# Deformable sampling on 32-row matmuls: padded rows first, pieces by rows, rows summed by identity matmuls, weights in uneven runs

## The diff under test

- `img_rows` is written straight from `x` in two halves, ahead of `xhat`, and no longer copied from `xhat`.
- The pieces go by rows instead of by groups; nine of them run, then the first half of the offset convolution, then the last three, then the second half. The taps are turned and summed in two parts (11 and 21 rows).
- `wx` is made in three runs of 256, 512 and 256 positions.
- A group's sampling matmul uses its own 32 rows of `wx` and of the image instead of all 128.
- The last sum over three rows is done by three accumulating identity matmuls, which replace VectorE's reduction and the transpose. GpSimd folds seven blocks from twelve to six, VectorE the eighth; VectorE folds all from six to three.

```diff
--- before.py
+++ after.py
@@ -597,7 +597,8 @@
 PIECES = [(y, min(PIECE, H - y)) for y in range(0, H, PIECE)]
 TILE_ROWS = P // W
 WARM_ROWS, WARM_OFFSETS, WARM_TAIL = 7, 8, (3, 4)
-THREE_POOL = (1, 3, 5)
+X_RUNS = (slice(0, 2 * P), slice(2 * P, 6 * P), slice(6 * P, N))
+ROWS_FIRST = H // 2 - SIDE
 WINDOW = TILE_ROWS + 2 * OFF_SCALE
 ROWS_SUMMED = WINDOW // 4
 
@@ -631,7 +632,6 @@
         weighed = [sb(f"weighed{i}", [P, WINDOW, GROUPS, GROUP_DIM]) for i in range(2)]
         six = [sb(f"six{i}", [P, WINDOW // 2, GROUPS, GROUP_DIM]) for i in range(2)]
         three = [sb(f"three{i}", [P, ROWS_SUMMED, GROUPS, GROUP_DIM]) for i in range(2)]
-        kv_t = [sb(f"kv_t{i}", [P, C]) for i in range(2)]
         front = ps("front", [P, HALVES, BANK])
         samples = [ps(f"samples{i}", [P, 2, BANK]) for i in range(2)]
         kv_ps = [ps(f"kv_ps{i}", [P, BANK]) for i in range(2)]
@@ -639,7 +639,7 @@
         names = ("rows_ready", "xhat_ready", "piece_done", "piece_act", "piece_dve", "u_done", "u_out", "u_turned",
                  "off_done", "tanh_done", "pos_link", "pos_done", "diag_done", "xs_done", "ys_done", "tanh_loaded", "gap_done", "wx_link",
                  "wx_done", "wy_link", "wy_done", "quads_in", "img_done", "sampled", "weighed_done", "six_done",
-                 "three_done", "kv_t_done", "kv_turned", "kv_out")
+                 "three_done", "kv_turned", "kv_out")
         S = {n: sems(f"{tag}_{n}") for n in names}
         q = Parts(f"{tag}_q", bufs["parts"][0], lambda h: samples[0][:, h, :], q_scale, sems)
 
@@ -647,8 +647,12 @@
         k_runs = [slice(a * P, b * P) for a, b in zip((0, *K_TILES), K_TILES)]
         k_from = [front[:, 0, :], front[:, 1, 0:k_runs[1].stop - BANK], samples[1][:, 0, 0:P]]
         k = Parts(f"{tag}_k", bufs["parts"][1], lambda h: k_from[h], 1.0, sems, k_runs)
-        ALL_PIECES = [(g, y, n) for g in range(GROUPS) for y, n in PIECES]
+        ALL_PIECES = [(g, y, n) for y, n in PIECES for g in range(GROUPS)]
+        PIECES_FIRST = GROUPS * sum(y < H // 2 for y, _ in PIECES)
         BANKS = 4
+
+        def xs_of(i):
+            return front[:, i % 2, 0:X_RUNS[i].stop - X_RUNS[i].start]
 
         def piece_bank(k):
             return samples[k % BANKS // 2][:, k % 2, :]
@@ -664,20 +668,23 @@
 
             norm.tensor(pe, kv_ps[0][0:C, 0:2], front[:, 0, :])
             keep_clock(pe, warm, kv_ps[1][:], WARM_ROWS)
-            pe.wait_ge(S["rows_ready"], 1)
-            for m, (g, y, n) in enumerate(ALL_PIECES):
-                if m >= BANKS:
-                    pe.wait_ge(S[("piece_act", "piece_dve")[m % 2]], (m - BANKS) // 2 + 1)
-                for j in range(SHIFTS):
-                    ins = pe.matmul(piece_bank(m)[32 * j:32 * j + 32, 0:n * SHIFT_W].rearrange("p (y x) -> p y x", x=SHIFT_W),
-                                    wq_groups[:, g, :], img_rows[:, y:y + n, j:j + SHIFT_W],
-                                    start=True, stop=True, skip_group_check=True)
-                ins.then_inc(S["piece_done"], 1)
-
-
-            pe.wait_ge(S["piece_act"], (len(ALL_PIECES) + 1) // 2)
-            pe.wait_ge(S["piece_dve"], len(ALL_PIECES) // 2)
-            for i in range(HALVES):
+            def pieces(of):
+
+                for m in of:
+                    g, y, n = ALL_PIECES[m]
+                    pe.wait_ge(S["rows_ready"], 1 if y + n <= H // 2 else HALVES)
+                    if m >= BANKS:
+                        pe.wait_ge(S[("piece_act", "piece_dve")[m % 2]], (m - BANKS) // 2 + 1)
+                    for j in range(SHIFTS):
+                        ins = pe.matmul(piece_bank(m)[32 * j:32 * j + 32, 0:n * SHIFT_W].rearrange("p (y x) -> p y x", x=SHIFT_W),
+                                        wq_groups[:, g, :], img_rows[:, y:y + n, j:j + SHIFT_W],
+                                        start=True, stop=True, skip_group_check=True)
+                    ins.then_inc(S["piece_done"], 1)
+
+            def offsets(i, taken):
+
+                pe.wait_ge(S["piece_act"], (taken + 1) // 2)
+                pe.wait_ge(S["piece_dve"], taken // 2)
                 for s in range(OFF_STEPS):
                     for g in range(GROUPS):
                         ins = pe.matmul(front[32 * g:32 * g + 32, i, :].rearrange("p (y x) -> p y x", x=W), w_off[:, s, :],
@@ -685,6 +692,10 @@
                                         start=(s == 0), stop=(s == OFF_STEPS - 1), skip_group_check=True)
                 ins.then_inc(S["u_done"], 1)
 
+            pieces(range(PIECES_FIRST + 1))
+            offsets(0, PIECES_FIRST)
+            pieces(range(PIECES_FIRST + 1, len(ALL_PIECES)))
+            offsets(1, len(ALL_PIECES))
 
             for i in range(HALVES):
                 pe.matmul(samples[0][:, i, :], qk_weights[:, 0].rearrange("p a b -> p (a b)"), xhat[:, half(i)], start=True,
@@ -700,37 +711,45 @@
                                     rows[:, y, :], start=True, stop=True, skip_group_check=True)
             ins.then_inc(S["ys_done"], 1)
 
-            for i in range(HALVES):
+            for i, run in enumerate(X_RUNS):
                 pe.wait_ge(S["diag_done"], i + 1)
-                pe.matmul(front[:, i, :], const["blocks"], diag[:].rearrange("p y x -> p (y x)")[:, half(i)],
+                if i >= 2:
+                    pe.wait_ge(S["wx_link"], i - 1)
+                pe.matmul(xs_of(i), const["blocks"], diag[:].rearrange("p y x -> p (y x)")[:, run],
                           start=True, stop=True).then_inc(S["xs_done"], 1)
 
             def turn_samples(t):
-                pe.wait_ge(S["kv_t_done"], t + 1)
+
+                pe.wait_ge(S["three_done"], t + 1)
                 if t == 0:
                     pe.wait_ge(S["gap_done"], 1)
-                pe.transpose(kv_ps[t // 4][0:C, (t % 4) * P:(t % 4 + 1) * P], kv_t[t % 2][:], ident).then_inc(S["kv_turned"], 1)
+                for r in range(ROWS_SUMMED):
+                    ins = pe.matmul(kv_ps[t // 4][0:C, (t % 4) * P:(t % 4 + 1) * P],
+                                    three[t % 2][:, r].rearrange("p g c -> p (g c)"), ident,
+                                    start=(r == 0), stop=(r == ROWS_SUMMED - 1), skip_group_check=True)
+                ins.then_inc(S["kv_turned"], 1)
 
             def k_run(i):
 
                 pe.wait_ge(S["kv_out"], i + 1)
                 if i == 0:
-                    pe.wait_ge(S["wx_link"], HALVES)
+                    pe.wait_ge(S["wx_link"], len(X_RUNS))
                 pe.matmul(k_from[i], qk_weights[:, 1].rearrange("p a b -> p (a b)"), kv[:, k_runs[i]], start=True, stop=True
                           ).then_inc(k.product_done, 1)
 
             pe.wait_ge(q.rest_done, HALVES)
             pe.wait_ge(S["img_done"], GROUPS)
             for t in range(CHUNKS):
-                pe.wait_ge(S["wx_done"], t // (CHUNKS // HALVES) + 1)
+                pe.wait_ge(S["wx_done"], sum(run.start <= t * P for run in X_RUNS))
                 for two in range(2):
                     n = t * 2 + two
                     if n >= 2:
                         pe.wait_ge(S["weighed_done"], n - 1)
                     for g in range(2):
+                        rows = slice(32 * (two * 2 + g), 32 * (two * 2 + g) + 32)
                         ins = pe.matmul(samples[two][:, g, 0:WINDOW * GROUP_DIM].rearrange("p (r c) -> p r c", c=GROUP_DIM),
-                                        wx[:, t * P:(t + 1) * P],
-                                        img[:, two * 2 + g, window_start(t):window_start(t) + WINDOW, 0:GROUP_DIM],
+                                        wx[rows, t * P:(t + 1) * P],
+                                        img[rows, two * 2 + g, window_start(t):window_start(t) + WINDOW, 0:GROUP_DIM],
                                         start=True, stop=True)
                     ins.then_inc(S["sampled"], 1)
                 if t >= 2:
@@ -759,14 +778,14 @@
             act.wait_ge(*q_scale_in)
             for h in range(HALVES):
                 q.first(act, h)
-            act.wait_ge(S["off_done"], 1)
+            act.wait_ge(S["off_done"], 2)
             act.activation(off[:], off[:], ACT.Tanh).then_inc(S["tanh_done"], 1)
 
-            for i in range(HALVES):
+            for i, run in enumerate(X_RUNS):
                 act.wait_ge(S["xs_done"], i + 1)
-                act.activation(wx[:, half(i)], front[:, i, :], ACT.Abs, bias=minus_x).then_inc(S["wx_link"], 1)
+                act.activation(wx[:, run], xs_of(i), ACT.Abs, bias=minus_x).then_inc(S["wx_link"], 1)
                 act.wait_ge(S["wx_link"], i + 1)
-                act.activation(wx[:, half(i)], wx[:, half(i)], ACT.Relu, bias=ones, scale=-1.0).then_inc(S["wx_done"], 1)
+                act.activation(wx[:, run], wx[:, run], ACT.Relu, bias=ones, scale=-1.0).then_inc(S["wx_done"], 1)
                 if i == 0:
                     act.wait_ge(S["gap_done"], 1)
                     act.activation(wy[:], wy[:], ACT.Abs).then_inc(S["wy_link"], 1)
@@ -788,10 +807,11 @@
```

(60 more changed lines are left out.)

## The program it belongs to

```python
def _L1_conv_ref(x, Wq, Wk, Wv, Wproj, bproj, scale, Woff1, Woff2):
    # B, DIM, H, W = 8, 96, 32, 32; GROUPS = 4; OFF_SCALE = 4; K1, K2 = 5, 11
    q = xt @ Wq.T
    qg = _group(q, b, h, w)
    off = conv(qg, Woff1, 'SAME') + conv(qg, Woff2, 'SAME')     # 5x5 and 11x11, 24 -> 2 channels
    offsets = jnp.tanh(off) * OFF_SCALE
    ys = by[None] + offsets[:, 0]
    xs = bx[None] + offsets[:, 1]
    kv = jax.vmap(_bilinear)(xg, ys, xs)                        # positions clipped to the image
    kvf = _ungroup(kv, b, h, w)
    k = kvf @ Wk.T
    v = kvf @ Wv.T
    ...                                                         # softmax attention, projection
x = x + _L1_conv_ref(_gn(x), ...)                               # _gn: group norm of the layer's input
```

## Where the time went without the edit

| | us |
|---|---|
| median of 3 runs | 396.2 (396.11 to 396.38) |
| the profiled execution's own time | 396.79 |
| its span, slowest of 8 cores (390.1 to 394.9) | 394.9 |
| TensorE matmul busy | 355.2 (90%) |
| VectorE busy | 304.4 (77%) |
| ScalarE busy | 205.2 (52%) |
| GpSimd busy | 46.9 (12%) |

### Its profile

The page is one execution under the profiler, slowest core; times in us unless marked ns, Lnnn a source line. Parts: engine busy times, 40 slices in busy tenths (PEclk is TensorE's granted clock), DMA queues, the critical chain, the costliest instruction groups (busy, mean ns, idle before and its releaser), DMA issues. The chain is left out here.

```text
span 394.9 us, 7174 instructions; the slowest of 8 cores (390.1 to 394.9 us)
## 1 busy us (share of the span) xinstructions
PE 355.2 (90%) x2907; PEld 163.6 (41%) x2907; DVE 304.4 (77%) x554; ACT 205.2 (52%) x251; POOL 46.9 (12%) x81
## 2 busy tenths in 40 slices
PE   7999999999999699998999999999896899979983
PEld 2455433333333253564564333333332333335782
DVE  4576899999991448787678999999912499998872
ACT  1353577777777324402434777777774369620310
POOL 7960000000000000175000000000000300000000
PEclk9999999999999999999999999999999699997998
DMA  7098000000001010000791000000000899930001
GB/s 194 18 234 194 0 2 3 1 2 2 2 2 48 0 42 2 0 0 2 168 227 34 2 1 2 2 2 2 4 2 2 90 120 120 124 26 0 2 3 43
DMA packets 42825, 17.05 MB, mean 43 GB/s; under 512 B 38344, under 2 KB 40040, under 8 KB 42792
## 3 DMA queue, kind: packets, MB, share of 16 engines
q1 hardware_dynamic: 42456, 16.32, 24.1%
q10 hardware_dynamic: 336, 0.27, 0.2%
HBM read 6.96 MB, written 0.68 MB: 19 GB/s over the span
## 5 line engine op out<-in xcount | busy, mean ns | idle before, releaser
L471 DVE TENSOR_REDUCE l_maxima<-l_banks 128x1 f32<-128x512 f32 x256 | 162.9, 679 | 15.4 <-PE l_banks L299 13.9
L446 ACT ACTIVATE l_probs<-l_scores 128x1024 f32<-128x1024 f32 x128 | 127.9, 1025 | 48.3 <-PE l_scores L323 48.3
L335 PE MATMUL l_banks<-l_probs,v_ext_sb 128*32 128x256 f32 x1024 | 81.4, 391 | 0.3 <-ACT l_weighed L440 0.3
L323 PE MATMUL l_scores<-q_swapped_sb,k_swapped_sb 64*128 64x512 f32 x138 | 55.0, 458 | 1.3 <-ACT l_probs L446 1.2
L299 PE MATMUL l_banks<-k_swapped_sb,q_swapped_sb 64*128 64x512 f32 x128 | 50.8, 458 | 0.0
L299 PE MATMUL l_banks<-k_stack_sb,q_stack_sb 64*128 64x512 f32 x128 | 49.4, 453 | 0.7 <-DVE k_stack_sb L465 0.7
L323 PE MATMUL l_scores<-q_stack_sb,k_stack_sb 64*128 64x512 f32 x118 | 47.5, 459 | 2.4 <-ACT l_probs L446 1.5
L335 PEld LDWEIGHTS l_banks<-l_probs,v_ext_sb 128*32 128x32 f32 x1024 | 20.4, 108 | 41.8 <-ACT l_probs L446 23.9
L323 PEld LDWEIGHTS l_scores<-q_swapped_sb,k_swapped_sb 64*128 64x128 f32 x138 | 21.7, 184 | 28.4 <-issue 19.6
L558 POOL TENSOR_TENSOR two_heads_sb<-l_turned,l_inv 128x96 f32<-128x96 f32 x16 | 5.6, 350 | 219.3 <-DVE l_inv L504 219.3
L323 PEld LDWEIGHTS l_scores<-q_stack_sb,k_stack_sb 64*128 64x128 f32 x118 | 18.6, 184 | 30.1 <-issue 18.0
(11 more groups left out here) (261 smaller groups left out, 452.6 us busy)
## 6 DMA issues: line engine op xcount, KB each, us to landing
toeplitz_sb<-taps_rows SPq DMA_DIRECT2D x4, 1152.0 KB, 22.1
q_swapped_sb<-q_stack_sb SPq DMA_DIRECT2D x16, 256.0 KB, 5.5
k_swapped_sb<-k_stack_sb SPq DMA_DIRECT2D x16, 256.0 KB, 6.0
w_conv_sb<-conv SPq DMA_DIRECT2D x1, 432.0 KB, 6.9
x_quads_sb<-xhat_sb SPq DMA_DIRECT2D x4, 96.0 KB
out<-x_sb SPq DMA_DIRECT2D x2, 192.0 KB, 2.1
w_sb<-w SPq DMA_DIRECT2D x2, 144.0 KB, 5.4
proj_sb<-proj SPq DMA_DIRECT2D x16, 18.0 KB
```

The lines of the kernel that those rows point to most:

```text
L323: ins = pe.matmul(scores[u % 2][:, i, :], rows(1, h)[:, c * P:(c + 1) * P], rows(0, h)[:, half(i)], start=True, stop=True)
L335: ins = pe.matmul(pv[32 * j:32 * j + 32, 0:QUARTER], v_ext[:, c, h, :], probs[:, u % PROBS, j * QUARTER:(j + 1) * QUARTER], start=(c == 0) ...
L446: act.activation(probs[:, u % PROBS, :], scores[u % 2][:].rearrange("p i n -> p (i n)"), ACT.Exp).then_inc(S["exp_done"], 1)
L471: ins = dve.tensor_reduce(maxima[:, h % 2, c, i:i + 1], ring[r % RING][:], AX.X, ALU.max)
```

## A guess before measuring

The prediction took the stage as one chain of engine handovers: projections, offsets, weights, then the loop. Its terms, -0.1 + 2.3 - 0.3 - 3.0 + 0.2 = -0.9 us, gave 395.3 us, 80% between 393.2 and 397.8.

## Measured

Change in run time: +0.88%.

| | us |
|---|---|
| before, median | 396.29 |
| changed, median of 6 runs (398.67 to 402.0) | 399.61 |
| ratio, 95% interval | 1.0088 (1.0071 to 1.0104) |
| changed, the profiled execution's own time; its span, slowest of 8 cores (391.9 to 398.3) | 400.06; 398.3 |

Times here are medians; of the eight runs of the kernel before with the new order alone, one of 411.70 us, with one die at a lower clock, is left out.

What follows compares the result with a forecast made beforehand.

Steps and rivals of the forecast that it cites:

- Start: Before the first projection: padded rows come about 1 us sooner, but TensorE came there without a wait; 0.1 us gain at most.
- Offsets: Projections and offsets: VectorE's image transposes, behind its last eviction, end near 157.6 us, offsets ready at about 160.6; +2.3 us.
- Weights: Between offsets and first weighing: with shorter matmuls the first weighing starts sooner relative to the offsets; -0.3 us.
- Loop: Eight blocks of 128 positions: reduction gone, 32-row matmuls side by side, about 1.9 instead of 2.33 us a block; -3.0 us.
- Tail: After the loop: last halving on VectorE instead of GpSimd and a longer sum on TensorE; +0.2 us.
- The other side named: Loop: 32-row matmuls do not overlap, TensorE needs 2.18 + 0.81 us a block, time 401 us; no separate chance given.

## Looking back

### Why the prediction was wrong

The stage is told in four links, medians of eight cores in one profiled execution of each kernel: offsets (first projection matmul to the end of the positions), weights (from there to the first weighing), loop (to the end of the last weighing), tail (to the end of k). Fillers are matmuls whose result nobody reads, issued to keep TensorE busy.

Main cause: TensorE lost its clock in this stage. The new order leaves it waiting 2.23 us for the positions, and the new loop gives it too little to do in its first blocks; on all eight cores the granted clock fell to half there, 1.2 instead of 2.4 GHz (before: 1.00 on all cores from 150 to 187 us). With fillers in both places (18 instead of 8 ahead of the positions, 11 more in the weights and the first three blocks) and nothing else altered, the clock stayed at 1.00 and the kernel took 395.55 us, 0.9987 of before, where the changed kernel took 399.61, 1.0088 of before. So holding the clock was worth about 4.0 us (1.0088 less 0.9987 of 396.3), more than the whole loss, although the added fillers themselves cost the loop 0.9 us.

**The step that failed: the clock.** The prediction (395.3 us, a gain of 0.9) summed every TensorE term at full clock and had no term for the clock, although its own offsets step, 2.3 us later behind an unchanged number of fillers, implied that TensorE would stand idle. In the changed kernel the weights took 6.74 us (median of the cores) against 4.90 with the clock held, and the loop 17.89 against 15.34 on the one core whose clock was back in time: 4.4 of the 4.55 us by which the stage grew (46.74 to 51.29).

**Start (padded rows written sooner), -0.1 us at most: right.** The earlier rows bring nothing; the first projection still follows the fillers.

**Offsets (image transposes behind VectorE's last eviction), +2.3 us: right mechanism, too small.** The image transposes, 5.03 us of VectorE, slid behind the last eviction, and the offsets came 2.7 us later (18.71 to 21.38). The transposes ended at 158.0 instead of the 157.6 us reckoned, and the two partial sums take 1.59 us against 1.45 for the old one. With the transposes alone moved back ahead of the last evictions the kernel took 393.91 us, 0.9946 of before (0.9919 to 0.9972): the offsets came 1.8 us sooner, the wait was gone, and in the traced execution only four cores still lost the clock, in the loop. The order by rows put alone into the kernel before took 400.07 us, 1.0104 of before (1.0066 to 1.0141): 2.7 us in the offsets and 1.0 in the weights.

**Weights (first weighing sooner after the offsets), -0.3 us: wrong.** With the clock held they took 4.90 against 5.04 us, a gain of 0.1; in the changed kernel they lost 1.7.

**Loop (no reduction on VectorE, 32-row matmuls side by side), -3.0 us: right at full clock only.** On the core with full clock it took 15.34 instead of 18.27 us, -2.9. The side-by-side 32-row matmuls took 0.77 us a block where the 128-row ones took 2.18. The Trainium skill ("TensorE: Matmul & The Clock Gate", part 3, packing small matmuls) says that matmuls on 32 rows in different row groups run concurrently; the trace agrees. On the other seven cores the loop took 17.6 to 18.8 us. Neither the identity matmuls nor the 32-row form as such did this: with 128 rows, the identity matmuls kept and 18 fillers, the clock stayed at 1.00 (loop 19.88 us, kernel 399.35); with 32 rows and fillers in the loop it stayed as well. With the 18 fillers ahead of the positions alone, TensorE was busy 2.52 of 4 us from 163 to 167 us on core 0, and then the clock fell on seven of eight cores (398.38 us). The Trainium skill ("TensorE: Matmul & The Clock Gate", part 1, on the clock gate) says that the low clock is the default and activity releases it; the traces agree in that the clock stayed where fillers or longer matmuls filled that part of the stage (on core 0, 3.96 of 4 us from 163 to 167 us with the 11 fillers, 3.86 of 4 from 167 to 171 us with 128 rows).

**Tail (last halving on VectorE, longer sum on TensorE), +0.2 us: too small.** 5.18 against 4.73 us, +0.45.

**The other side named, 32-row matmuls that do not overlap (401 us), did not occur.** The time landed near it for another reason.

At full clock the links add up to 2.67 - 0.14 - 2.93 + 0.45 = +0.05 us: by the stage alone no gain was to be had while the transposes stood late. Three things stay open. The kernel with fillers in both places has a stage 0.96 us longer than before (47.70 against 46.74, its loop carrying the fillers' 0.9 us) and yet a time 0.5 us shorter, with an interval that reaches from -1.1 to +0.1. In the profiled executions the difference lies in the last part of the program, which the change does not touch (median 92.7 against 93.9 us), and that part differs by more than this between the cores of one execution. Why some cores kept the clock where others lost it, on the same program and with the same waits, no run here tells. And early transposes and loop fillers were not run together.

### What to carry to other kernels

A change that makes TensorE's work shorter in a stage that another engine paces leaves TensorE waiting, and, as here, the clock can take back the whole gain: look at busy time and granted clock by stretch, on all cores, behind every place where TensorE's work shrinks or its input comes later, and size the fillers anew. When a stage is reordered on one engine, read what stands behind the moved wait on every other engine: a 5 us block in VectorE's program order became late because an eviction ahead of it did. Price a loop at both clocks before trusting its gain.

### What was not expected of the hardware

The clock fell with no single long wait: in the changed kernel with 18 fillers ahead of the positions the longest wait of TensorE in the weights and the first blocks was 1.01 us, and yet seven of eight cores went to half clock. The eighth had the same three waits (0.81, 1.01 and 0.37 us) and kept it. The same instructions on eight cores did not share one fate: with the image transposes moved early, in the traced execution, four cores kept the clock and four lost it, for a loop of 15.34 to 17.73 us. With the order by rows alone, so with the 128-row matmuls, the clock was back at 1.00 within 4 us and held through the loop; with the 32-row loop it stayed low for up to 17 us (from about 161.5 to 178.5 us on one core of the changed kernel, by its stretches).
